# Cross attention: query heads packed side by side and copied by transfers, passes unrolled, maximum items moved

### What does this kernel compute?

```python
def _mha(x, y, wq, wk, wv, ...):                    # x: 32 x 64 x 128, y: 32 x 1601 x 64
    xn = _ln(x, lnx_g, lnx_b)
    yn = _ln(y, lny_g, lny_b)
    q = jnp.einsum('bsc,hcd->bhsd', xn, wq)
    k = jnp.einsum('btc,hcd->bhtd', yn, wk)
    v = jnp.einsum('btc,hcd->bhtd', yn, wv)
    a = jax.nn.softmax(jnp.einsum('bhsd,bhtd->bhst', q, k) * D ** (-0.5), axis=-1)
    o = jnp.einsum('bhst,bhtd->bhsd', a, v)
    ...
```

### What does the change do?

- Two items "both" take the place of four "query": two groups of heads stand in the upper and the lower 64 partitions of one bank, so each head is computed once and not twice. ScalarE and VectorE write the high and low parts to a packed tile, and eight transfers put both groups into both partition halves of the query tiles.
- The loops over passes are unrolled on all engines.
- The items stand at other steps: two-bank items in front of and behind the sums, "rest" alone in steps 3 and 7, "both" in steps 9 and 11, "turn" in step 12; the context's means and variances are taken at steps 3 and 7, not 1 and 4.

```diff
             if ahead1:
-                for j, (m, late) in enumerate(((1, 0), (1, 0), (1, 1), (1, 0), (2, 0), (1, 0), (1, 0), (1, 0), (1, 0), (1, 0), (2, 0))):
-                    n = sum(len(t) for t in before + behind)
-                    before[j] += score[n:n + m]
-                    behind[j] += score[n + m:n + m + late]
+                at = iter(score)
+                for j in (0, 1, 2, 4, 5, 6, 8, 10):
+                    before[j].append(next(at))
+                    if j in (2, 4, 6, 8):
+                        behind[j].append(next(at))
+                before[3] += rest[:1]
+                before[7] += rest[1:]
                 before[11] += rows
             if ahead2:
                 if i % 2 == 0:
-                    behind[10] += turn + query[:1]
-                    before[12] += query[1:3]
-                    behind[12] += query[3:]
-                else:
-                    before[12] += turn
+                    before[9].append(both[0])
+                    before[11].append(both[1])
+                before[12] += turn
...
+                def place_queries(n, slot):
+
+                    sp.wait_ge(queries_ready, n + 1)
+                    for new, q in ((new_hi, q_hi), (new_lo, q_lo)):
+                        for r in range(2):
+                            for u in range(2):
+                                sp.dma_start(q[CY * u:CY * u + CY, slot:slot + 2, 512 * r:512 * r + 512], new[CY * r:CY * r + CY, :, :]).then_inc(queries_in, 16)
...
                         if not (last and i >= HB - 2):
                             context.load(sp, g * HB + (i + 2), slot_of(i + 2))
+                            if i % 2 == 0:
+                                place_queries(g * (HB // 2) + i // 2, slot_of(i + 2))
                         if not (last and i == HB - 1):
                             place_max(g * HB + (i + 1), slot_of(i + 1))
 
-                with sp.Fori(0, PASSES - 1) as g:
+                for g in range(0, PASSES - 1):
                     one_pass(g, False)
...
+                    elif kind == "both":
+
+                        dve.wait_ge(hi_done, ring.queries + 1)
+                        ring.queries += 1
+                        last = nc.vector.tensor_tensor(part_of(new_lo, item[1]), bank.rearrange("p (b n) -> p b n", b=2),
+                                                       part_of(new_hi, item[1]), ALU.subtract)
...
+                    if kind == "both" and item[1] == 1:
+                        dve.wait_ge(ring_done, ring.base + (n + 1))
+                        dve.sem_inc(queries_ready, 1)
...
+                def high_both(n, base, k, m):
+
+                    act.wait_ge(ring_filled, base + (n + 1))
+                    if m:
+                        act.wait_ge(queries_in, 128 * m)
+                    act.copy(part_of(new_hi, k), ps[:, RING + n % 3, :].rearrange("p (b n) -> p b n", b=2)).then_inc(hi_done, 1)
...
+                    elif kind == "both":
+                        for q in range(4):
+                            for r in range(2):
+                                last = nc.tensor.matmul(bank[CY * r:CY * r + CY, :].rearrange("p (b q s) -> p q b s", b=2, q=4)[:, q, :, :],
+                                                        w["query_fold"][:, 8 * r + 4 * item[1] + q, 0, :],
+                                                        w["xqT"][:, x * S:x * S + 2 * S].rearrange("p (b s) -> p b s", b=2), start=True, stop=True)
...
                             scores(x, i, j)
+                            if i % 2 == 1 and j == 0 and early:
+                                pe.wait_ge(queries_in, (g * (HB // 2) + (i + 1) // 2) * 128)
                             for item in early:
                                 put_ahead(ring, item, x, i)
...
-                with pe.Fori(0, PASSES - 1) as g:
+                for g in range(0, PASSES - 1):
                     one_pass(g, False)
```

More of the change, by code:

```diff
@@ L848, in __init__ @@
         self.parts = cut(3 + HB, 1).bitcast(F16).rearrange("p (v c) -> p v c", c=CY)
+        behind = flat[:, size * (4 + HB):size * (4 + HB) + HS].bitcast(F16).rearrange("p (v b n) -> p v b n", v=2, b=2)
+        self.new_hi, self.new_lo = behind[:, 0, :, :], behind[:, 1, :, :]
         self.ones = sb("ones", [P, TJ])
@@ L937, in cross_attention @@
         max_rows = sb("max_rows", [H // 2, P], F16)
+        new_hi, new_lo = context.new_hi, context.new_lo
         expd = sb("expd", [P, HELD, HS])
@@ L940, in cross_attention @@
         ring_filled, ring_done, hi_done = sem("ring_filled"), sem("ring_done"), sem("hi_done")
+        queries_ready, queries_in = sem("queries_ready"), sem("queries_in")
         max_ready, rows_ready, rows_in = sem("max_ready"), sem("rows_ready"), sem("rows_in")
@@ L959, in cross_attention @@
         query = [("query", k) for k in range(4)]
+        both = [("both", k) for k in range(2)]
         score = []
         for q in range(2):
-            score += [("long", k) for k in range(4 * q, 4 * q + 4)] + [("short", 4 * q), ("short", 4 * q + 2), ("rest", q)]
+            score += [("long", k) for k in range(4 * q, 4 * q + 4)] + [("short", 4 * q), ("short", 4 * q + 2)]
+        rest = [("rest", q) for q in range(2)]
         slots = lambda item: 2 if item[0] in ("long", "short") else 1
         rows = [("rows",)]
-        first = turn + query + score[:6] + [("turn2", 0), ("turn2", 1)] + score[6:] + rows
+        first = turn + query + score[:6] + rest[:1] + [("turn2", 0), ("turn2", 1)] + rest[1:] + score[6:] + rows
         def schedule(i, last):
@@ L972, in schedule @@
             if ahead1:
-                for j, (m, late) in enumerate(((1, 0), (1, 0), (1, 1), (1, 0), (2, 0), (1, 0), (1, 0), (1, 0), (1, 0), (1, 0), (2, 0))):
-                    n = sum(len(t) for t in before + behind)
-                    before[j] += score[n:n + m]
-                    behind[j] += score[n + m:n + m + late]
-                assert sum(len(t) for t in before + behind) == len(score)
+                at = iter(score)
[5 more added lines that the diff above has]
+                before[7] += rest[1:]
                 before[11] += rows
@@ L980, in schedule @@
                 if i % 2 == 0:
-                    behind[10] += turn + query[:1]
-                    before[12] += query[1:3]
-                    behind[12] += query[3:]
-                else:
-                    before[12] += turn
+                    before[9].append(both[0])
+                    before[11].append(both[1])
+                before[12] += turn
             return list(zip(before, behind))
         ITEMS = sum(slots(item) for i in range(HB) for step in schedule(i, False) for item in step[0] + step[1])
-        QUERIES, FIRST = 4 * (HB // 2), sum(slots(item) for item in first)
+        QUERIES, FIRST = HB, sum(slots(item) for item in first)
         PASSES = B // HB
@@ L1001, in take, with part_of @@
                 return n
+        def part_of(new, k):
+            return new[:, :, 256 * k:256 * k + 256]
         def slot_of(x):
@@ L1072, in _ @@
                 one_pass(0, False)
-                with pool.Fori(1, PASSES - 1) as g:
+                for g in range(1, PASSES - 1):
                     one_pass(g, False)
@@ L1143, in one_pass @@
                                     take(ring, item, x + 1, slot_of(i + 1))
-                                elif item[0] in ("turn", "query"):
+                                elif item[0] in ("turn", "both"):
                                     take(ring, item, x + 2, slot_of(i + 2))
@@ L1149, in one_pass @@
                                     maxima(ring, x + 1)
-                            if ahead2 and j == 1:
+                            if ahead2 and j == 3:
                                 context.means(dve, x + 2, slot_of(i + 2))
-                            if ahead2 and j == 4:
+                            if ahead2 and j == 7:
                                 context.variances(dve, x + 2)
@@ L1180, in _ @@
                 one_pass(0, False)
-                with dve.Fori(1, PASSES - 1) as g:
+                for g in range(1, PASSES - 1):
                     one_pass(g, False)
@@ L1229, in one_pass @@
                                 n = ring.take(item)
-                                if item[0] == "query":
-                                    high(n, ring.base, item[1], slot_of(i + 2))
+                                if item[0] == "both":
+                                    high_both(n, ring.base, item[1], g * (HB // 2) + i // 2)
                         sums_out(x)
-                with act.Fori(0, 2) as g:
+                for g in range(0, 2):
                     one_pass(g, False)
                 act.wait_ge(ternary, 3)
-                with act.Fori(2, PASSES - 1) as g:
+                for g in range(2, PASSES - 1):
                     one_pass(g, False)
@@ L1296, in put_ahead @@
                 def put_ahead(ring, item, x, i):
```

(2 more changed lines are left out.)

### What does the profiler show before the change?

How to read it: one execution, slowest core, us unless ns; L and a number is a source line. 1 busy time by engine, 2 the same in 40 slices (tenths; PEclk the granted TensorE clock), 3 DMA queues, 4 the chain that set the end, 5 groups by cost and what they waited for, 6 DMA issues and landing times. The chain is left out here.

```text
span 1736.6 us, 28078 instructions
## 1 busy us (share of the span) xinstructions
PE 1512.9 (87%) x10425; PEld 727.2 (42%) x10425; DVE 1125.0 (65%) x2190; ACT 701.4 (40%) x839; POOL 522.1 (30%) x419
## 2 busy tenths in 40 slices
PE   4687875499999999999999999999999976889879
PEld 3345544233333333433433333333433343464747
DVE  7767785688657656666666566576575147667574
ACT  1444442044444444444444444444444410432334
POOL 5112223234524324224224234234231013313030
PEclk9898887599999999999999999999999998999899
DMA  6000000200000000000000000000000000000000
GB/s 119 1 1 1 0 1 20 64 11 11 10 21 11 10 21 11 10 21 11 11 20 11 20 11 11 21 11 10 23 10 1 11 7 6 1 1 13 7 0 13
DMA packets 36100, 24.81 MB, mean 14 GB/s; under 512 B 19208, under 2 KB 31120, under 8 KB 35984
## 3 DMA queue, kind: packets, MB, share of 16 engines
q1 hardware_dynamic: 34096, 23.09, 5.3%
q10 hardware_dynamic: 1888, 0.01, 0.1%
HBM read 21.65 MB, written 1.05 MB: 13 GB/s over the span
## 5 line engine op out<-in xcount | busy, mean ns | idle before, releaser
L1223 ACT ACTIVATE cross_expd<-banks 128x1024 f32<-128x1024 f32 x384 | 392.3, 1025 | 382.8 <-PE banks L1310 370.9
L1327 PE MATMUL banks<-cross_expd,keys 128*64 128x512 f32 (+1 forms) x1664 | 399.5, 604 | 5.3 <-PE banks L1259 4.0
L1310 PE MATMUL banks<-cross_q_hi,cross_ctx_T 64*128 64x512 f16 x1536 | 294.7, 380 | 12.8 <-issue 8.4
L1310 PE MATMUL banks<-cross_q_lo,cross_ctx_T 64*128 64x512 f16 x1536 | 292.9, 378 | 0.0
L1101 DVE TENSOR_REDUCE cross_part_max<-banks 128x1 f32<-128x512 f32 x256 | 175.4, 685 | 143.3 <-PE banks L1273 142.9
L882 POOL TENSOR_TENSOR keys<-keys,context_mean 128x832 f32<-128x832 f32 x32 | 51.7, 1616 | 543.0 <-DVE context_mean L910 543.0
L1102 DVE TENSOR_REDUCE cross_part_max<-banks 128x1 f32<-128x512 f32 x256 | 174.1, 680 | 0.0
L1327 PEld LDWEIGHTS banks<-cross_expd,keys 128*64 128x64 f32 (+1 forms) x1664 | 102.9, 136 | 165.0 <-issue 123.1
L1273 PE MATMUL banks<-cross_ctx_T,cross_q_hi 64*128 64x512 f16 (+1 forms) x1024 | 151.1, 333 | 14.9 <-DVE cross_part_max L1101 9.1
L1310 PEld LDWEIGHTS banks<-cross_q_hi,cross_ctx_T 64*128 64x128 f16 x1536 | 74.9, 94 | 184.8 <-issue 118.2
L1106 DVE TENSOR_REDUCE cross_part_max<-banks 128x2 f32<-128x512 f32 x128 | 87.6, 685 | 51.1 <-PE banks L1273 50.7
(11 more groups left out here) (246 smaller groups left out, 2195.0 us busy)
## 6 DMA issues: line engine op xcount, KB each, us to landing
keys<-in_ctx SPq DMA_DIRECT2D x32, 384.0 KB
prep_x<-in_x SPq DMA_DIRECT2D x4, 256.0 KB, 4.4
li_a<-in_L_xattn_a_li_w SPq DMA_DIRECT2D x4, 256.0 KB, 4.4
attended<-in_L_ffn_expert_w SPq DMA_DIRECT2D x1, 1024.0 KB, 8.0
cross_q_hi<-cross_max_rows SPq DMA_DIRECT2D x64, 2.0 KB
fin_x<-in_x SPq DMA_DIRECT2D x4, 256.0 KB, 3.0
out_x<-fin_acc SPq DMA_DIRECT2D x4, 256.0 KB, 2.3
keys<-in_ctx SPq DMA_DIRECT2D x32, 16.2 KB
```

What stands on the lines that cost most here:

```text
L1223: act.activation(expd[:, e:e + 2, 512 * (j % 2):512 * (j % 2) + 512], two, ACT.Exp, scale=SCORE_SCALE / QUERY_SCALE).then_inc(exp_done, 1)
L1310: last = nc.tensor.matmul(ps[:, SCORE + 2 * k + r, :], ctx_T[rows, slot_of(i), at:at + P], q[rows, slot_of(i), 512 * half:512 * half + 512 ...
L1327: last = nc.tensor.matmul(ps[CY * half:CY * half + CY, SUM, :], ctx_n[0:m, slot_of(i), j, :], expd[0:m, k, 512 * half:512 * half + 512], s ...
```

### How long did it take before?

| | |
|---|---|
| time, median of 3 runs | 1735.98 us (1735.64 to 1745.05) |
| the profiled execution's own time, its span | 1738.36 us, 1736.6 us |
| mean granted TensorE clock | 0.957 |
| TensorE (PE) busy | 1512.9 us, 87% of the span |
| VectorE (DVE), ScalarE (ACT), GpSimd (POOL) busy | 65%, 40%, 30% |
| one copy of a query bank, ScalarE (L1198), one subtraction for the low part, VectorE (L1098) | 583 ns, 692 ns |
| one load of 1,024 KB, from issue to landing | 8.0 us |

### Faster or slower?

The edit cost 1.9% of the run time.

The changed kernel takes 1774.6 us (median of 4 runs, 1769.57 to 1776.97) against 1740.5 us before (median of 4 runs; the first three gave 1735.98 us): ratio 1.0192, 95% interval 1.0145 to 1.0238. It is slower, and outside the predicted range.

What follows compares the result with a forecast made beforehand. The prediction took TensorE's own time and waits to bound the stage. Gains of 33, 10 and 28 us and a 65 us loss gave 1736 - 71 + 65 = 1730 us, range 1690 to 1762.

Steps and rivals of the forecast that it cites:

- best case: Whole kernel: if the query transfers land in time, 1675 us is possible.
- The stand: TensorE before every second batch row: waits about 4.3 us for maxima queued behind query transfers, 15 times, adding 65 us.
- The step that failed: TensorE's wait for the maxima: priced at its length alone, about 4.3 us, 15 times, 65 us.
- worst case: Query transfers: each start costs 0.67 us, the megabyte lands in 8 us, TensorE stands 6.5 us a pair, 98 us; 1763 us.
- The narrow queries: Query matmuls on TensorE: 64-column halves side by side take about 2.0 us, saving 2.2 us a pair, 33 us for 15.
- The unrolled loops: Loop turns: TensorE's 1.50 us without work at each of seven turns goes, saving 10 us.
- The order of the maximum items: Maximum items on TensorE: new places remove most waits for reductions of "rest" items, saving 0.9 us a batch row, 28 us.

### Why was the prediction wrong?

The change made the kernel slower, 1774.6 us against 1740.5 us, because its eight query transfers per pair of batch rows start too late: TensorE stands 4.7 us, 15 times, until they and the row of maxima behind them have landed (71 us), and after each stand it runs 3 to 6 us at half clock (25 to 29 us). With the two query items moved from steps 9 and 11 to steps 3 and 7, nothing else changed, these 15 stands were gone and the kernel took 1715.9 us. With only the row of maxima sent ahead of the query transfers it took 1749.7 us, since TensorE then stood 53.0 us for the queries themselves.

The prediction was 1730 us, in a range of 1690 to 1762 us, from gains of 71 us and a loss of 65 us. (Its best case, 1675 us if the transfers land in time, does not follow from its own terms: 1736 - 71 = 1665 us.) Term by term:

- The stand was forecast at about 4.3 us for 15 pairs, 65 us, from ten transfer starts in a row and a landing behind them. It measured 4.67 to 4.79 us in all but one of the 15 (the first, 5.54 us), 71 us. Mechanism and size held. That the starts lengthen it was shown by adding four transfers of 32 bytes per pair: the kernel took 1814.5 us and the stands were 7.2 us and more. SyncE needs 2.47 us for these four starts, about as long as for four of 128 KB. The Trainium skill, page "Perfetto Trace Analysis", section "What 'DMA-bound' means", says that a kernel can be bound by the engine that issues transfers, whose busy time is descriptor generation and not the moving of data. These rows agree that the starts on the issuing engine bind here; what SyncE does in a start they do not show.
- The step that failed: the prediction took a stand to cost its own length, at an unchanged clock, also in its worst case (1763 us). Behind each stand the granted clock is 0.50 to 0.52, the 1.2 GHz level, for 3 to 6 us. Added up from the spacing of the matmuls some 29 us are lost by it (33 us, less 4 us that the same spacing shows at full clock). With matmuls of no use put into the stand the granted clock behind it stayed at 1.00 in all 15 places, and the kernel took 1752.6 us, 22 us less, although its scores started 6.5 us later in all. The Trainium skill, page "TensorE: Matmul & The Clock Gate", section "Part 1: The HAM clock gate (the "warmup" mystery)", says that the clock follows how busy TensorE has lately been; the pair of runs agrees.
- A loss that the prediction put at nothing: the context's variances, moved from step 4 to step 7, let GpSimd finish later (it waits 5.5 us a row for them, 3.0 us before), and the transposes in step 12 wait 0.85 us for it in every second row, 12.7 us. In these rows the transposes stood in step 12 before as well, without a wait. With the transposes put behind that step's sums the kernel took 1761.9 us, 12.7 us less. That the variances are the reason is read from the rows; no run moved them alone.
- The narrow queries were forecast to save 2.2 us a pair, 33 us. Before, they take 1.09 + 1.88 + 1.09 = 4.06 us, after, 2.06 us: 2.0 us, 15 times, 30 us. This term held.
- The unrolled loops were forecast at 10 us; unrolled alone they gave 15 us (1724.6 against 1739.7 us), since small gaps at the transposes shrink as well.
- The order of the maximum items was forecast at 0.9 us a batch row, 28 us. With the means, variances and transposes moved along, and before GpSimd's wait is taken off, it gives about 1.05 us a row in the old kernel, 34 us. The reason given, reductions that TensorE waits for, is shown for a part: the waits at the one-bank items, 12.7 us before, are gone; where the rest of the 34 us comes from the rows do not show, so that the size came near is partly luck. And the gain has a condition that the prediction did not name: with means and variances left at steps 1 and 4 the same order made the kernel slower, 1755.9 us, since VectorE's 1.2 us for the variances came ahead of reductions whose banks TensorE needed (some 34 us of waits).

The sum with the measured terms is 1740 - 15 - 30 - 34 + 71 + 29 + 13 = 1774 us; the kernel took 1774.6 us. So close a match is partly luck, since the terms of clock and order are known to a few us only. The gains, 79 us, were somewhat larger than forecast; the time came out higher because the losses were 113 us and not 65. Two of the three losses were missing from the sum, and the larger of them is the clock.

A later theory of mine also overreached. Moving the queries earlier was to give 110 us and gave 59: it priced the clock at 36 us, and with the stands gone the transposes waited for GpSimd in nearly every row, 34 us, and maximum items waited 22.6 us for VectorE. With the transposes behind the sums as well the kernel took 1682.8 us, as expected from those 34 us (1682). The clock's price is not settled to the microsecond: the kernel with matmuls put into the stands gives 22 us by the times and 18 us by the two ratios to the kernel before, so 25 to 29 us with the 6.5 us by which its scores start later.

### What carries over to other kernels?

When a chain of transfers is put between two stages, count the starts on the issuing engine and not only the bytes, and place the producer so far ahead that the last landing comes before the consumer; here moving the two query items four to six steps ahead was worth 59 us, and the transposes behind the sums another 33 us. Price a stand of TensorE as its length plus what the lower clock takes behind it (here 4.7 us and some 2 us), and look for that in the granted clock of the stretch after the stand. A schedule is one thing: an order of the items that gains 34 us with the rest of the schedule lost 17 us while VectorE's 1.2 us for the variances stood in the wrong step, and where a stand is removed other waits can grow.

### What did the runs show of the hardware that was not expected?

- A transfer's start holds SyncE about as long for 32 bytes (2.47 us for four) as for 128 KB (2.56 to 2.68 us for four).
- Matmuls of no use in a wait paid: 22 us of 1775 (18 us by the ratios to the kernel before), with the granted clock at 1.00 instead of 0.51 behind it.
- Short stands of TensorE at the loop's turn do not always leave the clock alone. With item order, means and transposes moved in the looped kernel, a stand of 1.87 us was followed by half speed (1.7 us lost) and one of 2.12 us was not (0.1 us lost); why one and not the other, these runs do not tell.
